# Padded image pairs, context divided by the sums, token-stationary convolution and folded projections in the front of a ViT tower

**Trace summary.** One profiled execution on the slowest core, in us unless ns is written; L12 is line 12 of the kernel. 1 busy time (PEld: TensorE's weight loads), 2 busy tenths in 40 slices (PEclk: granted clock), 3 DMA queues, 4 the chain that ended last, 5 costly groups with the idle time before them and its releaser, 6 DMA issues.

```text
span 339.9 us, 7257 instructions
## 1 busy us (share of the span) xinstructions
PE 261.3 (77%) x2094; PEld 211.5 (62%) x2095; DVE 170.2 (50%) x645; ACT 132.7 (39%) x205; POOL 150.2 (44%) x171
## 2 busy tenths in 40 slices
PE   0389888997985994988975598879999999998000
PEld 0134347755764773776542498779999999998000
DVE  0403424095858677199481544325555555554065
ACT  1003507428434750721111245435655555553002
POOL 8100000000037707734777778726666566666320
PEclk9999999999999999896989799979999999999655
DMA  6999628149477812100007314522343333332543
GB/s 191 307 322 353 250 65 348 29 113 265 150 244 244 314 29 81 48 7 27 29 10 124 91 45 64 83 34 42 50 54 53 50 50 50 52 50 28 125 138 123
DMA packets 37031, 40.24 MB, mean 118 GB/s; under 512 B 11189, under 2 KB 31187, under 8 KB 36625
## 3 DMA queue, kind: packets, MB, share of 16 engines
q1 hardware_dynamic: 27040, 34.48, 33.1%
q0 software_dynamic: 8384, 5.10, 11.3%
q10 hardware_dynamic: 1584, 0.39, 0.6%
HBM read 27.99 MB, written 12.40 MB: 119 GB/s over the span
## 4 chain that ended last, share of the span: by engine, by line
PE 44%; SPq 17%; DMA 13%; DVE 11%; ACT 8%; issue 5%; ACTq 2%; DVEq 0%; POOL 0%; POOLq 0%
PE bank L1267 19%; PE bank L1274 8%; SPq L331 6%; DMA wall<-in_xrim 5%; SPq L336 5%; DMA vblkT<-vT 4%; PE bank L1047 3%; PE bank L1127 3%; ACT vblk L570 2%; PE bank L1068 2%; DMA wall<-sums_odd 2%; PE bank L1134 2%; ACT rows L531 1%; PE bank L1085 1%; PE bank L1257 1%
## 5 line engine op out<-in xcount | busy, mean ns | idle before, releaser
L444 POOL DMA_INDIRECT lists<-rows,idx x64 | 63.0, 984 | 124.8 <-DVE idx L863 106.2
L1267 PE MATMUL bank<-kblk 128*128 128x128 f32 x640 | 82.3, 285 | 6.9 <-ACT kblk L637 4.2
L1267 PEld LDWEIGHTS bank<-kblk 128*128 128x128 f32 x640 | 78.3, 200 | 8.2 <-issue 8.2
L637 ACT ACTIVATE kblk<-wall 128x1024 f32 x40 | 42.2, 1057 | 21.5 <-issue 18.5
L627 ACT ACTIVATE vblkT<-bank 128x512 f32<-128x512 f32 x40 | 23.9, 597 | 52.8 <-PE bank L1267 52.8
L1047 PE MATMUL bank<-wall,wconv 128*128 128x512 f32 (+1 forms) x64 | 32.1, 648 | 14.9 <-DVE wconv L688 13.7
L1274 PE MATMUL bank<-wall,vblkT 128*128 x320 | 42.7, 277 | 0.7 <-DVE vblkT L937 0.7
L1274 PEld LDWEIGHTS bank<-wall,vblkT 128*128 128x128 f32 x320 | 39.1, 193 | 1.1 <-issue 0.9
L479 POOL DMA_INDIRECT sums_even<-kblk,ids x20 | 31.2, 1562 | 10.1 <-POOL waited L478 4.2
L479 POOL DMA_INDIRECT sums_odd<-kblk,ids x20 | 31.2, 1560 | 9.8 <-issue 8.6
L933 DVE COPY kblk<-bank 128x128 f32<-128x128 f32 x40 | 11.7, 292 | 44.2 <-PE bank L1257 44.2
(11 more groups left out here) (189 smaller groups left out, 328.1 us busy)
## 6 DMA issues: line engine op xcount, KB each, us to landing
wall<-in_wexp SPq DMA_DIRECT2D x16, 768.0 KB
wall<-in_xmain SPq DMA_DIRECT2D x3, 1536.0 KB, 10.0
kblk<-lists SPq DMA_DIRECT2D x40, 64.0 KB
wall<-in_taps SPq DMA_DIRECT2D x2, 960.0 KB, 8.6
wall<-in_xmain SPq DMA_DIRECT2D x2, 768.0 KB, 12.3
wall<-in_xrim SPq DMA_DIRECT2D x4, 384.0 KB, 12.9
sums_odd<-filler SPq DMA_DIRECT2D x1, 1088.0 KB, 5.5
kblk<-kT SPq DMA_DIRECT2D x32, 32.0 KB
```

The source lines that it names most:

```text
L444: pool.indirect_dma_start(out=lists, out_offset=bass.IndirectOffsetOnAxis(ap=idx[:, q, n:n + 1].bitcast(U32), axis=0), in_=rows[:, q * TPQ ...
L637: ac.activation(wcur[:, s, :], wall[:, bass.ds(e * WEXP, 2 * HID)], ACT.Copy).then_inc(wc_ok, 1)
L1267: last = T.matmul(bank[2 * s + c8 // HC][:, c8 % HC * P:(c8 % HC + 1) * P], wcur[:, s, c8 * P:(c8 + 1) * P], xT[:, s, :], start=True, stop ...
```

**Starting point.**

| what | us |
|---|---|
| median of 3 runs | 344.75 (342.79 to 349.01) |
| profiled execution, its own time | 341.75 |
| its span in the profile | 339.9 |
| PE busy | 261.3 (77%) |
| DVE busy | 170.2 (50%) |
| POOL busy | 150.2 (44%) |
| ACT busy | 132.7 (39%) |

**Task.**

```python
# patch tokens: image and its four one-pixel shifts, 16x16 patches
xs = concatenate([x, *shift4(x)], axis=-1)
y = conv(xs, conv_w, strides=(16, 16)) + conv_b
y = (y - mean(y)) * rsqrt(var(y) + 1e-3) * gamma + beta
h = y @ dense_w + dense_b
# attention over the 16 tokens of an image, 8 heads of 16
q, k, v = split(h @ w_qkv.T)
attn = softmax(q @ k.T * DK ** -0.5)
h = layernorm(h + (attn @ v) @ w_o.T)
# 16 experts in 4 groups: up to 2 groups, up to 2 experts of each
tw = routing_weights(h, Wr, br, Wgate, bgate)       # (N, 16), mostly 0
out = sum over e of tw[:, e] * ((silu(h @ W1[e]) * (h @ W3[e])) @ W2[e])
h = layernorm(h + out)
```

**Change tried.**

- Scores and context: instead of 32 stationary columns per image that run over into its neighbour, the queries and the probabilities are kept in two zero-padded tiles (`qpair`, `ppair`), and two matmuls add up into one strip. Scores and context fill one PSUM bank each instead of two.
- Softmax: the probabilities are no longer divided by their sums; the context is, on its way out of PSUM.
- Convolution: the tokens are stationary and the weights move, so that tokens come out as rows; the transposes after it go. The bias is a further row of the weights.
- Projections: gamma and the dense layer are folded into the query, key and value weights (`fold_weights`, `fold`), once at the start.
- The router's weights and list places are computed in fewer VectorE steps (ranks from the shifted logits, ahead of the exponentials; a scan for the running counts), and the reciprocal square root in one step fewer. This part of the diff isn't shown.
- The order of work in the loop, the places of `keep_clock` and the PSUM banks change. SyncE's program loses three small loads, which ScalarE issues; the rest of it is unchanged.

```diff
-        QB = bank[0]
-        CONV = [bank[0], bank[2], bank[0], bank[0]]
-        TOKM, ATT = bank[1], bank[1]
-        VT, CTX = bank[2:4], bank[2:4]
-        SC, KB, VB = bank[4:6], bank[4], bank[5]
-        PT, X1T, CNT = bank[6], bank[6], bank[6]
-        NORM, H0T, LG, CTXT = bank[7], bank[7], bank[7], bank[7]
+        CONV = [bank[0], bank[1], bank[0], bank[0]]
+        ATT = bank[1]
+        VT = bank[2:4]
+        SC, KB = bank[4], bank[4]
+        PT, CTX, CTXT, CNT = bank[5], bank[5], bank[5], bank[5]
+        NORM, VB = bank[6], bank[6]
+        X1T, LG, QB = bank[7], bank[7], bank[7]
...
-            for dst, src in ((dw, dense_w), (wqkv, wqkv_t), (wo, wo_t)):
-                sp.dma_start(dst[:, :], src).then_inc(dma_c, 16)
             load_x(1, 1)
...
+            for a in range(2):
+                pool.memset(qpair[a][:, :, 1 - a, :], 0.0).then_inc(zeros, 1)
+                pool.memset(ppair[a][:, :, 1 - a, :], 0.0).then_inc(zeros, 1)
...
+            def fold_weights():
+                ac.wait_ge(small_in, 96)
+                ac.activation(dwg[:, :], dw[:, :], ACT.Copy, scale=gam[:, 0:1]).then_inc(fold_ok, 1)
+                ac.wait_ge(fold_ps, 1)
+                ac.activation(dwgT, bank[7][:, 0:D], ACT.Copy).then_inc(fold_ok, 1)
+                ac.wait_ge(fold_ps, 2)
+                ac.activation(wf[:, 0:D], bank[6][:, 0:D], ACT.Copy, scale=SCALE)
+                ac.activation(wf[:, D:3 * D], bank[6][:, D:3 * D], ACT.Copy)
+                ac.activation(dbrow[:, :], bank[5][:, 0:D], ACT.Copy)
+                ac.activation(bf[:, 3:4], bank[4][:, 0:1], ACT.Identity, bias=dbcol[:, 0:1]).then_inc(fold_ok, 1)
+                ac.wait_ge(fold_ps, 3)
+                ac.activation(bf[:, 0:1], bank[4][:, 1:2], ACT.Copy, scale=SCALE)
+                ac.activation(bf[:, 1:3], bank[4][:, 2:4], ACT.Copy).then_inc(fold_ok, 1)
...
             def normed(q):
                 ac.wait_ge(ynt_ok, q + 1)
-                ac.activation(yT[:, q % 2, :], NORM[:, :], ACT.Identity, bias=bet[:, 0:1],
-                              scale=gam[:, 0:1]).then_inc(yt_ok, 1)
-            def embedded(q):
-                ac.wait_ge(h0t_ps, q + 1)
-                ac.activation(h0T[:, :], H0T[:, :], ACT.Identity, bias=dbcol[:, 0:1]).then_inc(h0t_ok, 1)
+                ac.activation(yT[:, q % 2, :], NORM[:, :], ACT.Copy).then_inc(yt_ok, 1)
...
-                ac.activation(kT[:, :], KB[:, :], ACT.Copy).then_inc(k_ok, 1)
+                ac.activation(kT[:, :], KB[:, :], ACT.Identity, bias=bf[:, 1:2]).then_inc(k_ok, 1)
...
             def queries_out(q):
                 ac.wait_ge(q_ps, q + 1)
-                ac.activation(qT[:, 0:QT], QB[:, :], ACT.Copy, scale=SCALE).then_inc(q_ok, 1)
+                for a in range(2):
+                    last = ac.activation(qpair[a][:, :, a, :], of_parity(QB, a), ACT.Identity, bias=bf[:, 0:1])
+                last.then_inc(q_ok, 1)
+            def probs_out(q):
+                ac.wait_ge(pt_ps, q + 1)
+                for a in range(2):
+                    last = ac.activation(ppair[a][:, :, a, :], of_parity(PT, a), ACT.Copy)
+                last.then_inc(pt_ok, 1)
...
-            conv_out(0)
+            fold_weights()
             patch_normed(0)
-            conv_out(1)
             normed(0)
-            embedded(0)
             keys_out(0)
             values_out(0)
             queries_out(0)
             patch_normed(1)
-            conv_out(2)
+            ac.wait_ge(zeros, 6)
             for q in range(NQ):
-                values(q, (0, 1))
+                values(q, (0, 1, 2, 3))
                 if q:
                     attention_normed(q - 1, range(TPQ))
-                else:
-                    values(q, (2, 3))
                 ac.wait_ge(sh_ok, q + 1)
                 ac.activation(sc[:, :, :], sc[:, :, :], ACT.Exp).then_inc(exp_ok, 1)
+                values(q, (4, 5))
+                probs_out(q)
                 if q:
-                    values(q, (2, 3))
                     x1_turned_out(q - 1)
-                values(q, (4, 5, 6, 7))
+                values(q, (6, 7))
                 if q and q + 1 < NQ:
                     patch_normed(q + 1)
                 if q:
                     ac.activation(lex[:, :, :], lsh[:, :, :], ACT.Exp).then_inc(lex_ok, 1)
                 if q + 1 < NQ:
                     normed(q + 1)
-                    embedded(q + 1)
-                if q == 1:
-                    conv_out(NQ - 1)
-                ac.wait_ge(pt_ps, q + 1)
-                ac.activation(pT[:, 0:QT], PT[:, :], ACT.Copy).then_inc(pt_ok, 1)
-                if q + 1 < NQ:
-                    keys_out(q + 1)
-                for h in range(2):
-                    ac.wait_ge(ctx_ps, 2 * q + h + 1)
-                    ac.activation(ctxs[:, 4 * h:4 * h + 4, :], CTX[h][:, :].rearrange("p (j d) -> p j d", d=D),
-                                  ACT.Copy).then_inc(ctx_act, 1)
-                if q + 1 < NQ:
-                    values_out(q + 1)
                 ac.wait_ge(ctxt_ps, q + 1)
                 ac.activation(ctxT[:, :], CTXT[:, :], ACT.Copy).then_inc(ctx_ok, 1)
                 if q + 1 < NQ:
+                    keys_out(q + 1)
+                    values_out(q + 1)
                     queries_out(q + 1)
...
             def patch_norm(q):
-                dve.wait_ge(ytok_ok, q + 1)
-                stats(lambda t: TOKM[:, t * P:(t + 1) * P], st6, mv, TPQ)
+                dve.wait_ge(conv_ok, q + 1)
+                if q:
+                    dve.wait_ge(yn_ok, q)
+                stats(lambda t: CONV[q][:, t * D:(t + 1) * D], st6, mv, TPQ)
                 rsqrt(rstd[:, :], mv[:, :, 1], TOK_EPS, TPQ)
                 nc.vector.scalar_tensor_tensor(out=pshift[:, :], in0=mv[:, :, 0], scalar=-1.0, in1=rstd[:, :],
                                                op0=ALU.mult, op1=ALU.mult).then_inc(pstat_ok, 1)
-            NH = NB * HEADS // 2
             def shift_scores(q):
                 dve.wait_ge(sc_ps, q + 1)
-                s3 = [SC[h][:, :].rearrange("p (a m) -> p a m", m=IMG) for h in range(2)]
-                for h in range(2):
-                    step(nc.vector.tensor_reduce(smax[:, h * NH:(h + 1) * NH], s3[h], AX.X, ALU.max))
-                settled()
-                for h in range(2):
-                    last = nc.vector.tensor_tensor(
-                        sc[:, h * NH:(h + 1) * NH, :], s3[h],
-                        smax[:, h * NH:(h + 1) * NH].unsqueeze(2).to_broadcast([P, NH, IMG]), ALU.subtract)
-                last.then_inc(sh_ok, 1)
-            def normalize_probs(q):
+                s3 = SC[:, :].rearrange("p (a m) -> p a m", m=IMG)
+                step(nc.vector.tensor_reduce(smax[:, :], s3, AX.X, ALU.max))
+                settled()
+                nc.vector.tensor_tensor(sc[:, :, :], s3, smax[:, :].unsqueeze(2).to_broadcast([P, TPQ * HEADS, IMG]),
+                                        ALU.subtract).then_inc(sh_ok, 1)
+            def sum_probs(q):
                 dve.wait_ge(exp_ok, q + 1)
                 step(nc.vector.tensor_reduce(ssum[:, :], sc[:, :, :], AX.X, ALU.add))
                 settled()
                 step(nc.vector.reciprocal(srec[:, :], ssum[:, :]))
-                settled()
-                nc.vector.tensor_tensor(sc[:, :, :], sc[:, :, :],
-                                        srec[:, :].unsqueeze(2).to_broadcast([P, NB * HEADS, IMG]),
-                                        ALU.mult).then_inc(pn_ok, 1)
+            def normalize_context(q):
+                dve.wait_ge(ctx_ps, q + 1)
+                settled()
+                nc.vector.tensor_tensor(ctxs[:, :, :], CTX[:, :].rearrange("p (a d) -> p a d", d=DK),
+                                        srec[:, :].unsqueeze(2).to_broadcast([P, TPQ * HEADS, DK]),
+                                        ALU.mult).then_inc(ctxn_ok, 1)
...
+                sum_probs(q)
                 if q:
                     router_logits(q - 1)
-                normalize_probs(q)
+                normalize_context(q)
                 if q:
+                    router_ranks(q - 1)
                     router_weights(q - 1)
                     list_places(q - 1)
-                if q == NQ - 1:
-                    early_tiles()
                 attention_norm(q)
+            early_tiles()
+            router_logits(NQ - 1)
+            router_ranks(NQ - 1)
             dve.wait_ge(trow_ps, 1)
             step(nc.vector.tensor_copy(expert_early[:, :], CNT[0:1, 0:EARLY]))
             step(nc.vector.tensor_scalar(place_early[:, :], CNT[0:1, P:P + EARLY], float(ROWS - P), None, ALU.min))
             settled()
             nc.vector.tensor_copy(tmp4[:, 2:3], tile_no[:, :]).then_inc(early_ok, 1)
-            router_logits(NQ - 1)
             router_weights(NQ - 1)
             list_places(NQ - 1)
-            nc.vector.tensor_copy(tail_row[:, :], base[0:1, TILES, :]).then_inc(tail_row_ok, 1)
...
```

(226 more changed lines are left out.)

167 lines of the change are left out of this document (59 added, 108 removed).

**Estimate beforehand.** The front was taken as one chain per quarter, then routing and an expert loop at TensorE's pace. Terms 11.5 + 1.4 + 1 - 1 + 1 + 4 - 4, about 14 us, less some unplaced VectorE time: 357 us, 348 to 365.

**After the run.** Run time went up by 6.1%.

| | before | after |
|---|---|---|
| median, us | 344.26 (342.79 to 349.01) | 364.61 (362.16 to 367.52) |
| ratio, 95% interval | 1 | 1.061 (1.050 to 1.072) |
| profiled execution, its own time | 341.75 | 363.77 |
| its span | 339.9 | 362.0 |
| PE busy, us | 261.3 | 253.8 |

What follows compares the result with a forecast made beforehand.

Steps and rivals of the forecast that it cites:

- the largest term: Third quarter's block copies on SyncE, behind the fourth convolution and three expert loads: issued and landing about 11.5 us late.
- The second quarter: Keys stand behind the context, but a dense product and its eviction go: minus 1 us.
- The start: ScalarE finishes weight folding before the first normalization of 1.5 us, hidden by the second convolution until now: plus 1.4 us.
- the third list of places: Last quarter: the router chain waits for the context, plus 4 us to this list.
- From the third list of places to the second tile's product: Stretch of 38.9 us: shorter VectorE chains and keep-clock matmuls moved into waits return about 4 us.
- The other side of the forecast: Half-width scores and softmax, fewer steps return 3 to 4 us per quarter, cancelling late copies: 343 us; no separate chance.

Runs made afterwards that it cites:

- all three kinds of edit: Changed kernel with third-quarter copies issued ahead of the fourth-convolution wait, 21 idle-time matmuls in TensorE's waits, and first normalization ahead of the folded weights: 347.18 us.

**Why the prediction was right in its main cause and wrong in its size.**

The forecast was 357 us, 348 to 365, slower: 1.036 times the 344.75 us known then, 1.009 to 1.059. Measured were 364.61 us, 1.061 times the time before with an interval of 1.050 to 1.072. The direction and the largest term held; the sum was too small by 7.6 us.

**Main cause: the third quarter's copies wait for the fourth convolution.** The changed TensorE program runs that convolution whole, behind the third quarter's keys, but SyncE, whose program is in order and was left as it was, waits for it before it copies those keys. The keys left PSUM at 101.0 us and the first copy was issued at 112.3. With only SyncE's order altered, so that the copies go first, the kernel took 353.19 us instead of 364.61: 11.4 of the 20 us, by a run that changed nothing else. The prediction had this as 11.5 us, from the order of the programs, some 3 us of matmuls, a convolution of 7.1 us and three loads of 0.73 us. That the size fits to 0.1 us is in part luck: from the keys' eviction on, the matmuls took 2.6 us, the convolution 7.2, the loads 0.4 each, and a store of finished rows, which the prediction left out, 0.8.

**The step that failed: matmul times taken at the full clock.** The prediction priced its other terms with durations of a kernel whose TensorE had been granted the full clock (1.00) up to 120 us, and asked only how the order of steps changes, not whether that clock would be kept. The change takes the pieces of the fourth convolution out of TensorE's waits in the second quarter. After it, TensorE was granted 0.60 of the full clock from 70 to 100 us, against 1.00 before: much of that stretch went by at 1.2 GHz instead of 2.4. The first dip follows a wait of 1.7 us for the first normalization, the next a wait of 4.6 us for the second quarter's copies. With idle-time matmuls (into a bank that nobody reads) in the waits for the copies and no other edit, the granted clock of the same stretch was 0.94. The Trainium skill, "TensorE: Matmul & The Clock Gate", Part 1, says that the throttled state is the default and that activity releases it. The run with the idle-time matmuls agrees, with 0.94 for 0.60. That it was the removed convolution pieces which had held the clock before is argued from the two timelines; no run put them back.

Three terms were mis-sized, the first by the clock, the other two by it and by matmuls on the chain:

- The second quarter, from its value transposes to the third quarter's keys, was forecast 1 us shorter; it took 21.8 us instead of 17.4. With idle-time matmuls in TensorE's waits for the copies it took 17.2 us, and with more of them in the waits among the value transposes too 15.8 us: at the full clock the new order is indeed 1.6 us shorter.
- The start was forecast 1.4 us longer, for a normalization of 1.5 us that now waits for the folded weights; it took 3.7 us longer. With the normalization put ahead of them the first keys' product took 1.12 us instead of 2.09, and the keys left 2.1 us earlier, in one execution. Most of the rest, 1.6 us (38.9 against 37.3), is likely the folding's own matmuls, which the prediction didn't price: in the changed kernel they hold TensorE for 1.2 us inside the second convolution and 0.6 us behind it. No run took them out.
- In the last quarter the third list of places (what the scatter of the third quarter's rows waits for) was forecast 4 us later, because the router's chain waits for the context; the stretch took 26.7 us instead of 20.4, 6.3 us more. VectorE did wait 3.0 us for the context there. But with the waits among the value transposes filled and four keep-clock matmuls ahead of the probabilities taken out, it waited as long and the stretch took 20.5 us, for VectorE's fewer steps gave the wait back (11.3 us from the router's logits to the list, the wait included, against 12.7 before). What cost was ahead of that: the rows of the changed kernel put 4.2 us to those four matmuls, which stand on the chain and not in a wait, and 2.0 us to value transposes at half clock (1.97 and 1.92 us instead of 1.20 and 1.06) and the layer norm behind them. The context itself ran at the full clock, 1.96 us. No run took out the four matmuls alone.

**Why filling the waits alone gave little.** With idle-time matmuls in the waits for the copies alone, the copies still late, the kernel gained 2.3 us of the 8 that were expected. The third quarter's keys left 4.6 us earlier, its first copy was issued 3.5 us earlier, but TensorE, after 3.5 us of waiting for the copied keys, began the scores only 2.3 us earlier, at half clock as without the edit (3.6 us), and the value transposes 1.7 us earlier. The third quarter then ran at a granted clock of 0.67 (120 to 140 us). What one stretch gains reaches the end only if the next doesn't lose it to its own wait.

**The other terms.** From the third list of places to the second tile's product, about 4 us were forecast to come back; 2.8 us did (36.3 us instead of 39.1). Against that, the fourth quarter's value transposes followed its keys 2.0 us sooner than before (12.3 us instead of 14.3), which was not forecast.

**The other side of the forecast.** The prediction named, as the strongest way to another end, that the halved score and softmax work returns 3 to 4 us per quarter, 343 us in all. As the kernel stood, that didn't happen: VectorE's work fell by 18 us and the end came later. With the copies on time, the first normalization early, TensorE's waits filled and the four matmuls gone, the kernel took 338.03 us, 0.986 of the time before (0.978 to 0.994), about 4 us less than the 342.00 us of the kernel before measured beside it. Even then the third list of places came only 1.2 us earlier than before (154.8 against 156.0 us), so 3 to 4 us per quarter never showed; the other 3 us between the profiled executions came behind it. The 4 us aren't the worth of the rewritten front alone either, since the kernel before was granted 0.81 from 136 to 144 us and was not run with idle-time matmuls. Beside the order of the copies (11.4 us), these edits undo 15.2 us (353.19 to 338.03): 6.0 with the early normalization and the waits for the copies filled, 9.2 with the waits among the value transposes filled and the four matmuls out. How these divide further was not measured one by one.

**What to carry to other kernels.**

When work moves on one engine, look up every wait for its semaphore on the others: in an in-order queue that serves two purposes, a wait that cost nothing can become the longest step, and the fix can be a line in the program that the change didn't touch: here it gave 11.4 us. Ask whether the changed order will keep the clock at which the matmuls were measured: work that is taken out of TensorE's waits may have been holding it. And a matmul that is to fill a wait must stand in one: on the chain, four of them cost 4.2 us. Where several causes act one behind the other, undo them together as well as singly: here the single gains add up to about 14.5 us, and a kernel with all three kinds of edit gained 17.4.

**What the runs showed of the hardware that was not expected.**

The clock was lost inside a stage that looked busy. With the copies on time and the waits for them filled, the value transposes of the second to fourth quarter still held a wait of 2.2 us for the layer norm and one of 1.2 to 1.3 us for the turned rows, and the context's 64 matmuls behind them took 3.2 to 3.4 us, at a granted clock of 0.55 to 0.59. With three and two idle-time matmuls in those waits (and the four keep-clock matmuls of the last quarter gone) they took 1.95 us in every quarter, and the second quarter, from its value transposes to the third quarter's keys, 15.8 us instead of 17.0. Such matmuls paid where TensorE waited anyway; four of them on the chain of the last quarter held it for 2.7 us there, and for 4.2 us at the lower clock of the changed kernel.
